# The feed-forward stretch: y transposed a group ahead, and a last pair of groups handled in halves

## What was changed

It transposes y of group i+1 ahead of the product of group i with Wo, and puts the splits of group i+1 ahead of the residual sum (VectorE) and ahead of the copies of aqT (ScalarE). In pass 7 VectorE takes sum and quantisation of group 7 ahead of fin of group 3 and the maximum of group 5, and GpSimd the power of group 7 ahead of the rounding of group 5. For groups 6 and 7 (LATE = 6) the bf16 casts are left out: the f32 rounded tile is transposed, and the constant is taken off in the eviction. VectorE rounds xn3 of these groups; maximum, rounding and eviction of hid go in halves of 512 columns, the rounding on VectorE and GpSimd, the eviction on ScalarE and VectorE. The last group gets a few matmuls whose result is not used (keep_warm).

```diff
--- before.py
+++ after.py
@@ -41,6 +41,7 @@
 LN_EPS, DEN_EPS, Q_EPS = 1e-5, 1e-6, 1e-5
 ROUND = 12582912.0
 CB = 3
+LATE = NG - 2
 
 
 def build(nc, x, ctx, ctxT, xWq, bq, xWk, bk, xWvT, bv, aWq, aWk, aWv, aWo, Wf, w1T, w2T,
@@ -93,6 +94,7 @@
         den = keep.take("den", [P, 2, 2 * HALF])
         rden = keep.take("rden", [P, 2, 2 * HALF])
         bqk = keep.take("bqk", [P, 4, DC])
+        hmax = keep.take("hmax", [P, 2])
         v_aug = Region(keep.at)
         keep_v = v_aug
         va = keep_v.take("va", [P, NG, H, VW])
@@ -225,6 +227,7 @@
         a_scale, ar_r, aq_r, aqT_mm, aqT_cp = (sem(n) for n in ("a_scale", "ar_r", "aq_r", "aqT_mm", "aqT_cp"))
         h_mm, h_act, h_scale, hr_r, hq_r, hqT_mm, hqT_cp, f2_mm, fin_r = (
             sem(n) for n in ("h_mm", "h_act", "h_scale", "hr_r", "hq_r", "hqT_mm", "hqT_cp", "f2_mm", "fin_r"))
+        hr_d, lT_mm, lT_a, lT_d = (sem(n) for n in ("hr_d", "lT_mm", "lT_a", "lT_d"))
 
         block = stack.enter_context(nc.Block())
 
@@ -394,16 +397,22 @@
 
             def round_h(g):
                 pool.wait_ge(h_scale, g + 1)
-                if g >= 1:
+                if 1 <= g <= LATE:
                     pool.wait_ge(hq_r, g)
-                nc.gpsimd.tensor_scalar(hr[:], hid[g % 2][:], qsc[:, 6, g:g + 1], ROUND, ALU.mult,
+                if g > LATE:
+                    pool.wait_ge(lT_mm, 2 * (g - LATE))
+                cols = slice(0 if g < LATE else HID // 2, HID)
+                nc.gpsimd.tensor_scalar(hr[:, cols], hid[g % 2][:, cols], qsc[:, 6, g:g + 1], ROUND, ALU.mult,
                                         ALU.add).then_inc(hr_r, 1)
 
             for i in range(NG + 2):
+                if i == NG - 1:
+                    rstd(2, i)
                 if 0 <= i - 2 < NG:
                     round_h(i - 2)
-                if i < NG:
+                if i < NG - 1:
                     rstd(2, i)
+                if i < LATE:
                     round_a(i)
 
 
@@ -557,7 +566,10 @@
                 act.wait_ge(aqT_mm, g + 1)
                 if g >= 1:
                     act.wait_ge(h_mm, 2 * g)
-                copy(aqT[:], b3[:].bitcast(BF16)[:, 0:D]).then_inc(aqT_cp, 1)
+                if g < LATE:
+                    copy(aqT[:], b3[:].bitcast(BF16)[:, 0:D]).then_inc(aqT_cp, 1)
+                else:
+                    nc.scalar.activation(aqT[:], b3[:, 0:D], ACT.Copy, bias=-ROUND).then_inc(aqT_cp, 1)
 
             def gelu(g):
                 if g >= 2:
@@ -575,24 +587,31 @@
                 nc.scalar.activation(hq[:], hr[:], ACT.Copy, bias=-ROUND).then_inc(hq_r, 1)
 
             def hqTc(g):
-                act.wait_ge(hqT_mm, g + 1)
+                if g < LATE:
+                    act.wait_ge(hqT_mm, g + 1)
+                else:
+                    act.wait_ge(lT_mm, 2 * (g - LATE) + 1)
                 if g >= 1:
                     act.wait_ge(f2_mm, g)
-                copy(hqT[:], b6.bitcast(BF16)).then_inc(hqT_cp, 1)
+                if g < LATE:
+                    copy(hqT[:], b6.bitcast(BF16)).then_inc(hqT_cp, 1)
+                else:
+                    nc.scalar.activation(hqT[:, 0:HC // 2, :], b0[:], ACT.Copy, bias=-ROUND).then_inc(lT_a, 1)
 
             yTc(0)
             act.wait_ge(s_mask, STEPS)
             for i in range(NG + 4):
                 if 0 <= i - 2 < NG:
                     gelu(i - 2)
+                if i + 1 < NG:
+                    yTc(i + 1)
+                if 0 <= i - 1 < LATE:
+                    cast_a(i - 1)
                 if 0 <= i - 1 < NG:
-                    cast_a(i - 1)
                     aqTc(i - 1)
                 if 0 <= i - 3 < NG:
                     hqTc(i - 3)
-                if i + 1 < NG:
-                    yTc(i + 1)
-                if 0 <= i - 2 < NG:
+                if 0 <= i - 2 < LATE:
                     cast_h(i - 2)
 
 
@@ -865,6 +884,8 @@
                 link(nc.vector.tensor_scalar(qsc[:, k + 1, g:g + 1], qsc[:, k, g:g + 1], Q_EPS, 1.0 / 127.0,
                                              ALU.max, ALU.mult))
                 nc.vector.reciprocal(qsc[:, k + 2, g:g + 1], qsc[:, k + 1, g:g + 1]).then_inc(ready, 1)
+
+            def output_scale(k, n, g):
                 nc.vector.tensor_scalar(qsc[:, k + 3, g:g + 1], qsc[:, k + 1, g:g + 1], wsum[:, 2 + n:3 + n],
                                         None, ALU.mult).then_inc(out_scale[n], 1)
 
@@ -875,12 +896,45 @@
                 dve.wait_ge(ln_out[2], g + 1)
                 link(nc.vector.tensor_reduce(qsc[:, 0, g:g + 1], xn3[:], AX.X, ALU.max, apply_absolute_value=True))
                 scales(0, 0, g, a_scale)
+                if g >= LATE:
+                    dve.wait_ge(a_scale, g + 1)
+                    if g == LATE:
+                        dve.wait_ge(aq_r, g)
+                    else:
+                        dve.wait_ge(aqT_mm, g)
+                    nc.vector.tensor_scalar(xr3[:], xn3[:], qsc[:, 2, g:g + 1], ROUND, ALU.mult,
+                                            ALU.add).then_inc(ar_r, 1)
+                output_scale(0, 0, g)
 
             def quant_h(g):
-                dve.wait_ge(h_act, 2 * g + 2)
-                link(nc.vector.tensor_reduce(qsc[:, 4, g:g + 1], hid[g % 2][:], AX.X, ALU.max,
-                                             apply_absolute_value=True))
+                if g < LATE:
+                    dve.wait_ge(h_act, 2 * g + 2)
+                    link(nc.vector.tensor_reduce(qsc[:, 4, g:g + 1], hid[g % 2][:], AX.X, ALU.max,
+                                                 apply_absolute_value=True))
+                    scales(4, 1, g, h_scale)
+                    output_scale(4, 1, g)
+                    return
+                for c in range(2):
+                    dve.wait_ge(h_act, 2 * g + c + 1)
+                    mark(nc.vector.tensor_reduce(hmax[:, c:c + 1], hid[g % 2][:, 512 * c:512 * c + 512], AX.X, ALU.max,
+                                                 apply_absolute_value=True))
+                settle()
+                link(nc.vector.tensor_tensor(qsc[:, 4, g:g + 1], hmax[:, 0:1], hmax[:, 1:2], ALU.max))
                 scales(4, 1, g, h_scale)
+                dve.wait_ge(h_scale, g + 1)
+                if g == LATE:
+                    dve.wait_ge(hq_r, g)
+                else:
+                    dve.wait_ge(lT_mm, 2 * (g - LATE))
+                nc.vector.tensor_scalar(hr[:, 0:512], hid[g % 2][:, 0:512], qsc[:, 6, g:g + 1], ROUND, ALU.mult,
+                                        ALU.add).then_inc(hr_d, 1)
+                output_scale(4, 1, g)
+
+            def hqTd(g):
+                dve.wait_ge(lT_mm, 2 * (g - LATE) + 2)
+                dve.wait_ge(f2_mm, g)
+                nc.vector.tensor_scalar(hqT[:, HC // 2:HC, :], b1[:].rearrange("p (c n) -> p c n", n=P), -ROUND, None,
+                                        ALU.add).then_inc(lT_d, 1)
 
             def final(g):
                 dve.wait_ge(f2_mm, g + 1)
@@ -891,15 +945,18 @@
                                                in1=res[:, g, :], op0=ALU.mult, op1=ALU.add).then_inc(fin_r, 1)
 
             for i in range(NG + 4):
+                if i == NG - 1:
+                    x2(i)
+                    quant_a(i)
                 if 0 <= i - 4 < NG:
                     final(i - 4)
+                if LATE <= i - 3 < NG:
+                    hqTd(i - 3)
                 if 0 <= i - 2 < NG:
                     quant_h(i - 2)
-                if i < NG:
-                    x2(i)
                 if i + 1 < NG:
                     yTc(i + 1)
-                if i < NG:
+                    x2(i)
                     quant_a(i)
 
 
@@ -1167,6 +1224,7 @@
             attention(STEPS - 1)
             yTt(0)
             numerators(STEPS - 1)
+            yTt(1)
 
 
             def project_out(g):
@@ -1182,11 +1240,15 @@
                 mm.then_inc(o_mm, 1)
 
             def aqTt(g):
-                pe.wait_ge(aq_r, g + 1)
+                pe.wait_ge(aq_r if g < LATE else ar_r, g + 1)
                 if g >= 1:
                     pe.wait_ge(aqT_cp, g)
                 for c in range(DC):
-                    mm = pe.transpose(b3[:].bitcast(BF16)[:, c * P:(c + 1) * P], aq[:, c * P:(c + 1) * P], identb[:])
+                    at = slice(c * P, (c + 1) * P)
+                    if g < LATE:
+                        mm = pe.transpose(b3[:].bitcast(BF16)[:, at], aq[:, at], identb[:])
+                    else:
+                        mm = pe.transpose(b3[:, at], xr3[:, at], ident[:])
                 mm.then_inc(aqT_mm, 1)
 
             def layer1(g):
@@ -1209,28 +1271,56 @@
                     mm = pe.transpose(b6.bitcast(BF16)[:, c * P:(c + 1) * P], hq[:, c * P:(c + 1) * P], identb[:])
                 mm.then_inc(hqT_mm, 1)
 
+            def late_hqTt(g):
+                n = g - LATE
+                for c in range(2):
+                    pe.wait_ge((hr_d, hr_r)[c], (n + 1, g + 1)[c])
+                    if n == 0:
```

(31 more changed lines are left out.)

## What the kernel has to compute

```python
x = x + xattn(layernorm(x), ctx, ctx)            # cross attention
x = x + attn(layernorm(x), ...)                  # its last step: y @ Wo
x = x + ffn(layernorm(x), w1, w2)
# ffn, on the 32 x 32 tokens of width 256, hidden width 1024:
def quant_act(x):
    scale = 127.0 / clip(max(abs(x), axis=-1, keepdims=True), 1e-5, None)
    return clip(round(x * scale), -128.0, 127.0) / scale
def bitlinear(x, w): return einsum('bsi,oi->bso', quant_act(x), quant_weight(w))
h = gelu(bitlinear(x, w1)); return bitlinear(h, w2)
```

## Baseline

| what | us or share |
|---|---|
| device time, median of 3 | 289.79 |
| device time of the profiled execution | 289.39 |
| its span | 287.6 |
| PE, DVE, ACT, POOL busy | 89%, 58%, 51%, 45% |
| L399 POOL rounding 128x1024, mean | 1.119 |
| L881 DVE maximum 128x1024, in the last pass | 1.22 |
| L413 ACT copy of aqT; of hqT, in the last passes | 0.38; 1.02 |
| L307 POOL power (lnr), mean | 0.546 |

### Its profile

The page is one execution under the profiler, slowest core; times in us unless marked ns, Lnnn a source line. Parts: engine busy times, 40 slices in busy tenths (PEclk is TensorE's granted clock), DMA queues, the critical chain, the costliest instruction groups (busy, mean ns, idle before and its releaser), DMA issues.

```text
span 287.6 us, 6503 instructions
## 1 busy us (share of the span) xinstructions
PE 256.9 (89%) x2554; PEld 198.3 (69%) x2554; DVE 165.7 (58%) x435; ACT 145.2 (51%) x269; POOL 129.9 (45%) x133
## 2 busy tenths in 40 slices
PE   8976559799999797999999999999989898999653
PEld 8953437576677475777777777777768787888532
DVE  3467455865552344256665555555555779889840
ACT  1331513443444677355555666555543266888662
POOL 1332000531021666098896968585895024332330
PEclk9999759999999899799999999999999999999996
DMA  7999999950094101001010010100000000000011
GB/s 227 341 390 396 236 395 390 394 204 2 1 334 142 36 0 39 2 1 39 0 37 5 2 38 2 39 2 0 2 2 2 0 2 1 22 18 21 19 35 38
DMA packets 18477, 27.74 MB, mean 96 GB/s; under 512 B 1424, under 2 KB 11792, under 8 KB 18448
## 3 DMA queue, kind: packets, MB, share of 16 engines
q1 hardware_dynamic: 17008, 26.35, 27.1%
q10 hardware_dynamic: 1440, 0.99, 1.1%
HBM read 26.28 MB, written 1.05 MB: 95 GB/s over the span
## 4 chain that ended last, share of the span: by engine, by line
PE 70%; SPq 9%; DVE 7%; DMA 4%; ACT 4%; issue 4%; POOL 1%; POOLq 0%; DVEq 0%; ACTq 0%
PE b L1103 15%; PE b L910 12%; PE b L911 10%; PE b L912 10%; PE b L1128 6%; PE b L1116 6%; DMA cT<-in_ctxT 4%; SPq L171 3%; SPq L262 2%; PE b L1000 2%; PE b L981 2%; PE b L1219 2%; PE b L1158 1%; SPq L258 1%; DVE qsc L881 1%
## 5 line engine op out<-in xcount | busy, mean ns | idle before, releaser
L531 ACT ACTIVATE phi<-b 128x512 f32<-128x512 f32 x64 | 34.8, 596 | 45.7 <-PE b L1103 45.7
L351 POOL TENSOR_TENSOR sq_lo<-sq,sq_hi 128x512 fp32r<-128x512 f32 x32 | 40.8, 1284 | 28.8 <-ACT sq_hi L475 28.2
L741 DVE CAST x_hi<-b 128x512 fp32r<-128x512 f32 x32 | 22.1, 692 | 53.4 <-ACT sq_hi L475 53.4
L307 POOL TENSOR_TENSOR lnr<-lnv,mh 128x1 f32<-128x1 f32 x16 | 8.7, 546 | 56.1 <-DVE lnv L624 56.1
L910 PE MATMUL b<-nT_lo,wp_hi 128*128 128x512 f32 x64 | 27.2, 424 | 0.0
L474 ACT ACTIVATE sq<-b 128x512 f32<-128x512 f32 x32 | 19.2, 599 | 13.9 <-PE b L912 13.8
L911 PE MATMUL b<-nT_hi,wp_lo 128*128 128x512 f32 x64 | 25.5, 398 | 0.0
L912 PE MATMUL b<-nT_hi,wp_hi 128*128 128x512 f32 x64 | 25.3, 395 | 0.0
L743 DVE TENSOR_TENSOR x_lo<-b,x_hi 128x512 fp32r<-128x512 f32 x32 | 22.1, 691 | 1.1
L1116 PEld LDWEIGHTS b<-phi,phi 128*64 128x64 f32 x512 | 16.2, 138 | 7.7 <-issue 5.1
L910 PE MATMUL b<-wo_lo,yT_hi 128*128 128x256 f32 x64 | 18.6, 290 | 2.4 <-DVE yT_lo L845 2.4
(11 more groups left out here) (145 smaller groups left out, 643.8 us busy)
## 6 DMA issues: line engine op xcount, KB each, us to landing
cT<-in_ctxT SPq DMA_DIRECT2D x8, 1028.0 KB, 13.1
cn<-in_ctx SPq DMA_DIRECT2D x8, 1024.0 KB, 14.6
wv_raw<-in_aWv SPq DMA_DIRECT2D x1, 1024.0 KB, 18.8
wp_raw<-in_aWq SPq DMA_DIRECT2D x8, 128.0 KB, 2.2
wp_raw<-in_aWk SPq DMA_DIRECT2D x8, 128.0 KB, 2.3
w_raw<-in_w1T SPq DMA_DIRECT2D x1, 1024.0 KB, 4.9
w_raw<-in_w2T SPq DMA_DIRECT2D x1, 1024.0 KB, 7.7
wo<-in_aWo SPq DMA_DIRECT2D x1, 1024.0 KB, 10.2
```

The source lines that it names most:

```text
L351: nc.gpsimd.tensor_tensor(sq_lo[s % 2][t][:], sq[s % 2][t][:], sq_hi[s % 2][t][:].bitcast(F32), ALU.subtract).then_inc(sq_l, 1)
L531: nc.scalar.activation(phi[s % 2][t][a][:], (b2, b3)[a][:], ACT.Exp).then_inc(f_exp, 1)
L741: nc.vector.tensor_copy(x_hi[s % 2][t][:], proj_bank(s, t)).then_inc(x_h, 1)
```

## Expected

From group 2 on, VectorE's own queue was taken to bound as much as TensorE. A last gelu 3.3 us late, less a tail 1.5 us shorter, made about +2 us: 291.8 us, range 289.3 to 293.8.

## Measured

Slower: a run takes 1.4% more time than it did.

The changed kernel takes 293.54 us (median; 290.53 to 294.73), the kernel before 289.22 in the same comparison. The ratio is 1.0144, with a 95% interval of 1.0089 to 1.02: slower by about 4.2 us. The profiled execution took 294.73 us with a span of 291.2 us, against 289.39 and 287.6.

A forecast was written before the change was run, and what follows sets the result against it.

The forecast's parts named there:

- the longer pass: VectorE, groups 3 to 6: yT_lo ahead of the residual sum makes a pass about 6.55 us, 0.4 more.
- the path to the last gelu: Group 5's late scale, rounding and cast, then ScalarE's in-order queue: last gelu starts at about 279.4, 3.3 us late.
- The sum of group 7: VectorE, pass 7: no longer behind fin and the maximum of group 5, it comes at about 268.8, against 268.51.
- the tail behind the last gelu: Last gelu's start to the end of fin: halves and no cast make it 7.9 us instead of 9.4, 1.5 less.
- wait for the previous group's eviction 1.3: In the new tail, between the last gelu (1.25) and its maxima (1.3): a wait of 1.3 us.
- +3.3 - 1.5: Whole kernel: last gelu 3.3 us late, tail after it 1.5 us shorter, together about +2 us.
- fin of group 3: VectorE, pass 7: fin, like the maximum of group 5, now follows quant_a(7); no size of its own given.

## Afterwards

### Why the prediction was right, and which of its terms missed

The kernel became slower, as forecast; 293.54 us is within the range of 289.3 to 293.8, but near its upper end: I had said 291.8, two microseconds over before, and it is four. The path by which it became slower is the one forecast; that the time still lay within the range is in part luck, as a gain of 1.5 us in the sum did not come.

**The main cause of the loss is VectorE's new order in pass 7.** Sum and quantising of group 7 go ahead of the maximum of group 5, which therefore starts at 272.30 us of the span and not at 266.89. With this order (and GpSimd's, which goes with it) taken back and the rest of the change kept, the kernel took 288.62 us instead of 293.54. Group 5 still has its cast, and on ScalarE, which executes in order, this cast stands ahead of the gelu of group 6 and the copy of aqT(7). ScalarE waited 5.05 us for the rounding of group 5, and the whole queue behind it shifted. The Trainium skill, page "PSUM — Partial Sum Buffer", section "Engine vs sequencer instructions", states that the queues of ScalarE, VectorE and GpSimd are strictly first in, first out; the trace agrees.

**Right: the longer pass.** I expected that yT_lo ahead of the residual sum leaves VectorE's wait for GpSimd's power empty and makes a pass 6.55 us instead of 6.15, with the sum of group 6 near 264.6. Measured: 6.51 us and 264.45. Alone, this part made the kernel 0.8% slower (291.35 us), which is a smaller share of the loss than pass 7.

**Right: the path to the last gelu.** Scale of group 5, rounding, cast, gelu of 6, two copies, gelu of 7: forecast start 279.4, measured 278.85. That is 2.84 us later than before, where I had 3.3. Two small misses cancel in part: the scale was ready at 273.91 and not near 274.4, and the gelu waited 0.30 us for the first layer, which TensorE ran at half of its clock. The sum of group 7, forecast for 268.8, came at 268.21, and this bought nothing.

**Missed: the tail behind the last gelu.** I had 7.9 us from its start to the end of the last fin, 1.5 us less than the 9.4 of before; it took 10.1, or 0.7 more than before. The failing term is "wait for the previous group's eviction 1.3": between the end of the last gelu (280.31) and the start of its maximum (283.41) lie 3.1 us. VectorE first had to evict the transposes of group 6, and TensorE came to them late, since it ran the first layer of 7 and the second layer of 5 at half of its clock. I took the terms of the new tail from rows at full clock, while the 9.4 us that I set them against hold the old kernel's last product at half clock (1.89 us, where its others took 1.05). With the old order of pass 7 this wait is 1.56 us (277.70 to 279.26), and the tail 8.37 us. So even with the clock up the tail is 1.0 us shorter than before, and not 1.5. The other terms measured: gelu 1.46 (I had 1.25), maxima 1.3, scales 0.6, rounding 0.5, transposes and eviction 2.0 (I had 1.6), product and fin 1.2.

So the sum was not +3.3 - 1.5 but, in the two profiles, +2.84 + 0.74 = +3.58 us; the medians differ by 4.3. TensorE's half clock is a good part of what the order of pass 7 cost in the changed kernel: 0.30 us ahead of the last gelu and about 1.8 behind it (10.12 us against 8.37 with the old order, where the clock stayed up). It is not peculiar to this order: the clock also fell to half for some 3 us with the transposes ahead alone and with the halves alone, in both with the old order.

**Missed in part: fin of group 3.** I listed that it comes late, but not that TensorE's second layer of group 4 waits for it, 2.4 us. It did not matter: with this fin put back ahead of the sum of group 7, and the maximum of group 5 left late, the kernel took 293.71 us.

**The handling of groups 6 and 7 in halves, without casts, does win.** Alone it made the kernel 1.1% faster (286.16 us). Together with the transposes ahead it gave a ratio of 0.9971 (288.62 us), the product of the two parts taken alone (0.9893 and 1.0079), each known to 0.3 or 0.4%. VectorE's new order in pass 7 costs 5.0 us over that, between about 3 and 7 by the intervals. Put alone into the old kernel the same order cost less by the ratio: 0.6% without the five longest of ten runs, 1.4% by the medians of all.

What stays open: what makes some runs of a kernel shorter than others. With the new order of pass 7 put alone into the old kernel, ten runs lay in two clusters, at 290 to 291 and at 293 to 296 us, and one of the four runs of the changed kernel took 290.53. In the first case the mean granted clock was 0.963 or 0.964 in the short runs and 0.941 to 0.953 in the long ones, so there the clock has a part. In the changed kernel it was 0.965 in the run of 290.53 us and in one of 293.57, so the clock alone does not sort these. No trace of a short run exists.

### What to carry to other kernels

When one group's work is pulled ahead on an engine, look for the older group that is pushed back, and follow it through the in-order queues of the other engines: here 5.4 us of delay of a maximum, on a group that still had its cast, ate an improvement that had been worth 1.1% alone (286.16 us) and made the whole 1.4% slower than before. Before moving an instruction, also see whether it was filling a wait, as yT_lo filled the 0.73 us for GpSimd. Where a change opens gaps on TensorE, a tail costed from full-clock rows is too short; take a second sum from rows at half clock.

### What the runs showed of the hardware

**The granted clock.** Matmuls of the changed kernel, then one of the kernel with the old order of pass 7, then one of the old kernel with groups 6 and 7 in halves alone:

```profile
272.53 1.86 PE L1297 MATMUL b<-w2q,hqT 128*128 128x256 bf16 x8 [2.42 <-DVE fin L944]
...
279.38 1.91 PE L1297 MATMUL b<-w2q,hqT 128*128 128x256 bf16 x8
...
274.60 0.44 PE L1247 MATMUL b<-ident,xr 128*128 128x128 f32 x2 [2.66 <-DVE xr L903]
...
271.67 0.69 PE L1247 MATMUL b<-ident,xr 128*128 128x128 f32 x2 [1.85 <-DVE xr L903]
```

In the changed kernel the clock fell to half at about 272 us, in TensorE's wait of 2.42 us, and stayed there up to 282 although TensorE was busy for 3.90 of the last 4 us. The same second-layer product of eight matmuls took 1.05 us at full clock and 1.91 at half. With the old order of pass 7 TensorE waited 2.66 us and the clock did not fall; in the halves alone it waited 1.85 us and the clock fell (0.62 from 271.5 to 272, then 0.50). So the length of one wait alone did not decide it. The Trainium skill, page "TensorE: Matmul & The Clock Gate", section "What's actually happening", has the throttled state as the default, released by activity. This agrees with the changed kernel with unused matmuls put into TensorE's gaps: there the clock stayed at 1.00 from 268 to 282 us, at the price of a longer queue (294.57 us).

**Rounding on two engines at once.** The timeline of the changed kernel, VectorE and GpSimd:

```profile
278.72 0.48 DVE L929 TENSOR_SCALAR hr<-hid,qsc 128x512 f32<-128x512 f32 x1
...
278.77 0.99 POOL L405 TENSOR_SCALAR hr<-hid,qsc 128x512 f32<-128x512 f32 x1 [3.65 <-DVE qsc L886]
```

GpSimd's half takes 0.99 us, where all 1024 columns alone took it 1.12. Its rounding of 256 columns took 0.48 us, so a straight line between the two gives about 0.69 us for 512 (an estimate), and 0.99 is 0.3 more: most of the 0.43 us that were left of VectorE's half (0.48 us, begun 0.05 us earlier). The Trainium skill, page "SBUF — State Buffer", section "SBUF: two separate sides", describes one port pair that VectorE, in its two-port modes or with two inputs in SBUF, and GpSimd share as an exclusive lock, where the later one blocks for the whole instruction. The trace is in line with it, but no run has GpSimd's half without VectorE's beside it. Splitting this rounding saved 0.13 us and not half.
